# Finished node tiles normed and stored inside the edge loop, and the second norm's u kept in the product's own bank

## The edit

Inside the loop, in rounds 2 to 24, the engines take in two finished node tiles per round: ScalarE copies two tiles of acc to held (k = 2), TensorE takes off the mean with a matmul into the bank ps_t[0] (k = 3), VectorE does the statistics (k = 4 and 5), ScalarE the square root (k = 6), VectorE the reciprocal and ScalarE two scalings and the issue of the store (k = 7). Three of the 49 tiles are left for after the loop. The bank ps_t[0] had held u of the second norm; u is now written over the second product in its own bank ps_h, and the wait before the next product into this bank is for y instead of u. The rounds 1 and 2, which were passes of the hardware loop, are written out. The general path for other target layouts keeps the old tail; it does not run on these inputs.

```diff
         def dve_scale_shift2(bank, rstds):
             for t in range(T):
-                ins = nc.vector.scalar_tensor_tensor(ps_u[:, t, :], bank[:, t, :], rstds[:, t:t + 1], beta2_bc[:],
+                ins = nc.vector.scalar_tensor_tensor(bank[:, t, :], bank[:, t, :], rstds[:, t:t + 1], beta2_bc[:],
                                                      op0=ALU.mult, op1=ALU.add)
...
-        def dve_leaky2(slot):
-            return nc.vector.tensor_tensor(y[:, slot, :, :], ps_u, u_low[:], ALU.max)
+        def dve_leaky2(slot, bank):
+            return nc.vector.tensor_tensor(y[:, slot, :, :], bank[:], u_low[:], ALU.max)
...
# rounds
-            step(0, {q: q + 1 for q in ahead}, {0: 1, -1: 0})
-            with eng.Fori(1, R) as r:
+            for r in range(3):
+                step(r, {q: r * B + q + 1 for q in ahead}, {0: r + 1, -1: r})
+            with eng.Fori(3, R) as r:
...
# TensorE
                         if live(r, k, 6):
                             g6 = Back(counts, turns, k, 6)
-                            pe.wait_ge(u_ready[g6.place], g6.count)
+                            pe.wait_ge(y_ready[g6.place], g6.count)
                         pe.wait_ge(z_ready[g.place], g.count)
                         pe_second_product(g.buf, ps_h[g.buf]).then_inc(h_ready[g.place], 1)
...
+                    if k == 3 and pair(r):
+                        pe.wait_ge(node_held, r - 1)
+                        if not isinstance(r, int) or r > 2:
+                            pe.wait_ge(fin_ready, r - 2)
+                        for j in range(2):
+                            mm = nc.tensor.matmul(ps_f[:, j, :], held[:, j, :], less_mean[:], start=True, stop=True)
+                        mm.then_inc(fT_ready, 1)
...
# ScalarE, at the end of a step
                         act.wait_ge(u_ready[g5.place], g5.count)
-                        act_low2().then_inc(low_ready[g5.place], 1)
+                        act_low2(ps_h[g5.buf]).then_inc(low_ready[g5.place], 1)
+                    if k == 2 and pair(r):
+
+                        act.wait_ge(acc_done, r * 2)
+                        if not isinstance(r, int) or r > 2:
+                            act.wait_ge(fT_ready, r - 2)
+                        nc.scalar.copy(held[:].rearrange("p j c -> p (j c)"),
+                                       acc[:, bass.ds(r * (2 * P) + (MARGIN - 4 * P), 2 * P)]).then_inc(node_held, 1)
+                    if k == 6 and pair(r):
+                        act.wait_ge(mvf_ready, r - 1)
+                        nc.scalar.activation(stdf[:, 0, 0:2], mvf[:, 0, 0:2, 1], ACT.Sqrt,
+                                             bias=eps_col[:, 0:1]).then_inc(stdf_ready, 1)
+                    if k == 7 and pair(r):
+                        act.wait_ge(rstdf_ready, r - 1)
+                        if not isinstance(r, int) or r > 2:
+                            act.wait_ge(out2_done, (r - 2) * 16)
+                        for j in range(2):
+                            ins = nc.scalar.activation(fin2[:, j, :], ps_f[:, j, :], ACT.Copy,
+                                                       scale=rstdf[:, 0, j:j + 1])
+                        ins.then_inc(fin_ready, 1)
+                        act.wait_ge(fin_ready, r - 1)
+                        act.dma_start(out[bass.ds(r * (2 * P) - 4 * P, 2 * P)].rearrange("(t p) c -> p t c", p=P),
+                                      fin2[:]).then_inc(out2_done, 16)
...
# VectorE, ahead of y
+                    if k == 4 and pair(r):
+                        dve.wait_ge(fT_ready, r - 1)
+                        for j in range(2):
+                            ins = nc.vector.bn_stats(stf[:, 0, j, :], ps_f[:, j, :])
+                        ins.then_inc(stf_ready, 1)
+                    if k == 5 and pair(r):
+                        for j in range(2):
+                            ins = nc.vector.bn_aggr(mvf[:, 0, j, :], stf[:, 0, j, :])
+                        ins.then_inc(mvf_ready, 1)
+                    if k == 7 and pair(r):
+                        dve.wait_ge(stdf_ready, r - 1)
+                        nc.vector.reciprocal(rstdf[:, 0, 0:2], stdf[:, 0, 0:2]).then_inc(rstdf_ready, 1)
+                    if norm2:
                         dve.wait_ge(low_ready[g5.place], g5.count)
-                        dve_leaky2(g5.place).then_inc(y_ready[g5.place], 1)
+                        dve_leaky2(g5.place, ps_h[g5.buf]).then_inc(y_ready[g5.place], 1)
```

More of the change, by code:

```diff
@@ L133, in gnn_layer @@
         dst_max = sb("dst_max", [S, J], F32)
-        miss = sb("miss", [S, 3, J], F32)
+        miss = sb("miss", [S, 4, J], F32)
+        first_col = sb("first_col", [S, 1], F32)
         base_col = sb("base_col", [S, 1], F32)
@@ L171, in gnn_layer @@
         seg_wide = x_all[:, 4 * NB:4 * NB + 4 * T, :].rearrange("p (t n) c -> p t (n c)", n=4)
+        held = sb("held", [P, 2, P], F32)
+        fin2 = sb("fin2", [P, 2, C], F32)
+        fin3 = sb("fin3", [P, NN - 2 * (R - 1), C], F32)
         stf = sb("stf", [P, 2, 4, 6], F32)
@@ L187, in gnn_layer @@
         wide_banks = ps_c + ps_h
-        ps_u = ps_t[0][:].rearrange("p (t c) -> p t c", t=T)
+        ps_l = ps_t[0][:].rearrange("p (t c) -> p t c", t=T)
+        ps_f = ps_t[0][:, 0:2 * C].rearrange("p (t c) -> p t c", t=2)
         iota_ps = ps_t[1][:, 0:W]
@@ L268, in gnn_layer @@
         sums_done = sem("sums_done")
+        node_held = sem("node_held")
+        out2_done = sem("out2_done")
         fT_ready = sem("fT_ready")
@@ L293, in gnn_layer, with pair @@
         LAST = (G + 6) // K
+        LATE = 2 * (R - 1)
+        assert 0 < NN - LATE <= 4 and R > 4
+        def pair(r):
+            return not isinstance(r, int) or 2 <= r <= R
         def rounds(eng, step):
@@ L312, in both_paths @@
             eng.wait_ge(base_ok, 1)
-            misses = eng.value_load(base_i[0:1, S:S + 1], min_val=0, max_val=3 * G)
+            misses = eng.value_load(base_i[0:1, S:S + 1], min_val=0, max_val=4 * G)
             with eng.If(misses == 0):
@@ L333, in act_high1, with act_low2 @@
                                         scale=g1_col[:, 0:1])
-        def act_low2():
-            return nc.scalar.activation(u_low[:], ps_u, ACT.Copy, scale=SLOPE)
+        def act_low2(bank):
+            return nc.scalar.activation(u_low[:], bank[:], ACT.Copy, scale=SLOPE)
         def pe_source_rows(bank, slot):
@@ L473, in general, with fast @@
                 table_stored()
[L475 to L487, removed]
+                for n in range(NQ):
+                    m = batch(n)
+                    full = m if 4 * n + m < NN or NL == P else m - 1
+                    sp.wait_ge(fin_ready, n + 1)
+                    if full:
+                        sp.dma_start(out[4 * n * P:(4 * n + full) * P].rearrange("(t p) c -> p t c", p=P),
+                                     fin[:, n % NB, 0:full, :]).then_inc(out_done[n % NB], 16)
+                    if full < m:
+                        sp.dma_start(out[(NN - 1) * P:N], fin[0:NL, n % NB, full, :]).then_inc(out_done[n % NB], 16)
+                for q in range(NB):
+                    sp.wait_ge(out_done[q], 16 * outs(NQ, q))
+            def fast():
+                rounds(sp, step)
+                full = NN - LATE if NL == P else NN - LATE - 1
+                sp.wait_ge(fin_ready, R)
+                sp.dma_start(out[LATE * P:(LATE + full) * P].rearrange("(t p) c -> p t c", p=P),
+                             fin3[:, 0:full, :]).then_inc(out_done[0], 16)
+                if NL < P:
+                    sp.dma_start(out[(NN - 1) * P:N], fin3[0:NL, full, :]).then_inc(out_done[0], 16)
+                sp.wait_ge(out_done[0], 16 * (1 + (NL < P)))
+            both_paths(sp, fast, general)
         @block.gpsimd
@@ L520, in _ @@
             nc.gpsimd.iota(node_row[:].rearrange("p (w q) -> p w q", q=3), [[1, GW], [0, 3]], base=0,
-                           channel_multiplier=0, allow_small_or_imprecise_dtypes=True).then_inc(const_ok, 1)
+                           channel_multiplier=0, allow_small_or_imprecise_dtypes=True)
+            nc.gpsimd.iota(first_col[:], [[0, 1]], base=MARGIN - P, channel_multiplier=P,
+                           allow_small_or_imprecise_dtypes=True).then_inc(const_ok, 1)
             for q in range(NB):
@@ L676, in general @@
                     act.wait_ge(gen["u"], n)
[L677 to L697, removed]
+                    act_low2(ps_h[0]).then_inc(gen["low"], 1)
@@ new lines, in general @@
+                for n in range(NQ + 1):
+                    if n < NQ:
+                        m = batch(n)
+                        act.wait_ge(mvf_ready, n + 1)
+                        nc.scalar.activation(stdf[:, n % 2, 0:m], mvf[:, n % 2, 0:m, 1], ACT.Sqrt,
+                                             bias=eps_col[:, 0:1]).then_inc(stdf_ready, 1)
+                    if n >= 1:
+                        o = n - 1
+                        q = o % 2
+                        m = batch(o)
```

(88 more changed lines are left out.)

## The program it belongs to

```python
def layer_norm(h, g, b):
    m = mean(h); v = mean((h - m) ** 2)
    return (h - m) * rsqrt(v + EPS) * g + b

ef = concatenate([x[src], x[dst]], axis=1)
h = leaky_relu(layer_norm(ef @ w1 + b1, g1, be1), 0.2)
h = leaky_relu(layer_norm(h @ w2 + b2, g2, be2), 0.2)
h = h * edge_weight[:, None]
out = segment_sum(h, dst, N)
x = layernorm(x + out)            # no scale, no shift
```

## Where the time went without the edit

| | us |
|---|---|
| profiled execution | 1086.18 |
| its span | 1084.4 |
| DVE busy | 934.9 (86%) |
| PE busy | 831.2 (77%) |
| ACT busy | 758.3 (70%) |
| POOL busy | 750.7 (69%) |
| chain that ended last: POOL | 63% of the span |
| chain that ended last: issue | 23% of the span |
| gathers (L526), 784 of them | 743.8 busy, 949 ns each, 279.5 idle before them as issue |

### Its profile

How to read it: one execution, slowest core, us unless ns; L and a number is a source line. 1 busy time by engine, 2 the same in 40 slices (tenths; PEclk the granted TensorE clock), 3 DMA queues, 4 the chain that set the end, 5 groups by cost and what they waited for, 6 DMA issues and landing times.

```text
span 1084.4 us, 23961 instructions
## 1 busy us (share of the span) xinstructions
PE 831.2 (77%) x5674; PEld 659.0 (61%) x5674; DVE 934.9 (86%) x2819; ACT 758.3 (70%) x3843; POOL 750.7 (69%) x812
## 2 busy tenths in 40 slices
PE   4557888888877777777777777777778777777775
PEld 4545666666666665666656566666666656666565
DVE  3655899999998898889889888888988898898886
ACT  2436688778877777776767777777777767777665
POOL 2176777777777777777777777777777777777710
PEclk9767899999999999999999999999999999999988
DMA  7674333333333333333323333333333333333204
GB/s 187 179 204 123 87 91 88 89 89 87 80 87 88 79 86 89 82 82 89 88 76 89 89 81 84 89 85 80 89 87 81 86 87 87 80 87 89 54 16 119
DMA packets 110781, 100.59 MB, mean 93 GB/s; under 512 B 57614, under 2 KB 85771, under 8 KB 110712
## 3 DMA queue, kind: packets, MB, share of 16 engines
q0 software_dynamic: 25184, 51.63, 19.4%
q1 hardware_dynamic: 85504, 48.33, 16.7%
q10 hardware_dynamic: 72, 0.40, 0.2%
HBM read 88.25 MB, written 11.63 MB: 92 GB/s over the span
## 4 chain that ended last, share of the span: by engine, by line
POOL 63%; issue 23%; SPq 3%; DVE 3%; PE 3%; DMA 1%; ACT 1%; POOLq 1%; DVEq 0%; ACTq 0%
POOL a_src L526 63%; SPq L390 1%; SPq L400 1%; PE ps_h L729 1%; DMA dst_table<-tab_dst 1%; ACT x_all L695 1%; PE ps_c L729 0%; SPq L468 0%; DVE tab_rest L901 0%; POOLq L539 0%; DVE tab_dst L907 0%; PE ps_c L857 0%; DVE ps_t L362 0%; DMA src_table<-tab_src 0%; DMA a_src<-src_table,idx_slot 0%
## 5 line engine op out<-in xcount | busy, mean ns | idle before, releaser
L526 POOL DMA_INDIRECT a_src<-src_table,idx_slot x784 | 743.8, 949 | 285.3 <-issue 279.5
L322 ACT ACTIVATE junk<-ps_c 128x128 bf16<-128x128 f32 x784 | 206.4, 278 | 243.9 <-PE ps_c L809 242.7
L339 PE MATMUL ps_c<-a_src,ident 128*128 128x512 f32 x392 | 217.4, 637 | 124.7 <-DMA a_src<-src_table,idx_slot 118.4
L362 DVE SCALAR_TENSOR_TENSOR ps_t<-ps_h,rstd,beta_bc 128x128 f32<-128x128 f32 x784 | 220.8, 349 | 0.1
L349 PEld LDWEIGHTS ps_h<-mid,z 128*128 128x128 f32 x1568 | 210.5, 195 | 7.7
L1048 DVE TENSOR_SCALAR seg<-ps_t,dst_rel,ew_all 128x64 f32<-128x64 f32 x784 | 213.3, 332 | 0.0
L322 ACT ACTIVATE junk<-ps_h 128x128 bf16<-128x128 f32 x784 | 211.5, 316 | 0.0
L349 PE MATMUL ps_h<-mid,z 128*128 128x128 f32 x1568 | 211.2, 279 | 0.0
L821 PE MATMUL ps_o<-seg,y 128*128 128x64 f32 x1568 | 207.9, 276 | 3.0 <-DVE y L367 3.0
L322 ACT ACTIVATION_READ_ACCUMULATOR junk<-ps_h 128x1 f32 x784 | 194.8, 250 | 0.0
L821 PEld LDWEIGHTS ps_o<-seg,y 128*128 128x128 f32 x1568 | 191.2, 192 | 3.5 <-DVE y L367 3.5
(11 more groups left out here) (143 smaller groups left out, 564.8 us busy)
## 6 DMA issues: line engine op xcount, KB each, us to landing
dst_bc<-dst_dram SPq DMA_DIRECT2D x98, 252.0 KB
a_src<-src_table,idx_slot POOLq DMA_INDIRECT x784
win<-dst_table SPq DMA_DIRECT2D x196, 31.5 KB
dst_table<-tab_dst SPq DMA_DIRECT2D x12, 384.0 KB, 2.9
src_table<-tab_src SPq DMA_DIRECT2D x12, 256.0 KB, 3.3
out<-x_all SPq DMA_DIRECT2D x12, 256.0 KB, 2.4
x_all<-in_x SPq DMA_DIRECT2D x3, 768.0 KB, 11.3
idx_slot<-src_idx SPq DMA_DIRECT2D x98, 4.0 KB
```

The source lines that it names most:

```text
L322: ins = nc.scalar.activation(junk[:, which, junk_buf, t, :], bank[:, t, :], ACT.Square, accum_out=sums[:, t:t + 1])
L339: nc.tensor.matmul(bank[:], ident[:], a_src[:, slot, :, :], start=True, stop=True)
L362: ins = nc.vector.scalar_tensor_tensor(ps_u[:, t, :], bank[:, t, :], rstds[:, t:t + 1], beta2_bc[:], op0=ALU.mult, op1=ALU.add)
L526: nc.gpsimd.indirect_dma_start(out=dest, out_offset=None, in_=table, in_offset=bass.IndirectOffsetOnAxis(ap=index, axis=0)).then_inc(done, 16)
```

## Expected

The prediction took GpSimd's gathers to bound the kernel before, and a slower ring through the wait for y afterwards. Ring +75 to 95 us, less 21 us of tail, made it 54 to 74 us slower: 1144 us, range 1098 to 1172 us.

## Timing with the edit

The kernel now needs 8.6% more time.

The changed kernel takes 1180.6 us (1177.3 to 1181.0, four runs) against 1086.0 us for the kernel before: a ratio of 1.0864, 95% interval 1.0839 to 1.0889. It is slower by 94.6 us, and 8.6 us above the upper end of the range. An execution over 1.5% above the fastest of its kernel is left out of a ratio; one was, of 1145.2 us, where the node work is run with u in its own bank.

What follows compares the result with a forecast made beforehand.

Steps and rivals of the forecast that it cites:

- What bounds the loop before: Middle of the loop: groups of 512 edges take 4.94 us each, the pace of the gathers on GpSimd.
- The tail: After the last accumulate: 29.5 us serial tail shrinks to an estimated 8 us for three tiles, about 21 us off.
- The wait for y closes a ring: TensorE's second product waits for VectorE's y: a one-step ring of 5.30 us, above 4.94 us, costing 75 to 95 us.
- The node work: In the loop: VectorE and ScalarE get about 1 and 2 us more per eight-group round, some landing on the ring.
- The rival outcome: TensorE's order leaves room for the late product, gathers keep 4.94 us, only the shorter tail shows: about 1065 us; faster 0.12.

## Review

### Why the direction was right and the size was not

The main cause of the 94.6 us is two additions to a loop that had been paced by its gathers, of about equal weight. One is TensorE's wait for y before the second product. The other is the store that ScalarE waits for and issues between the work of two groups. Without the store the changed kernel took 1130.0 us instead of 1180.6 us. With the wait for u restored (and without the small matmul that takes off the mean, for which no bank was free), and the store left in, it took 1125.3 us, and with neither wait nor store 1071.6 us, less than the 1086.0 us of before.

From 1086.0 us the sum is +37 us for the wait (measured alone), −16.5 us for the shorter tail (read from the traces), +24 us for the rest of the node work beside that wait, and +51 us for the store. The 24 us are what is left up to the 1130.0 us of the kernel without the store; its rounds agree, with 41.6 us instead of the 40.6 us of the wait alone, 23 times. Where the wait is for u, the same rest is nearly hidden by the gathers. How the 24 us divide between the small matmul and the other operations was not tried.

- **What bounds the loop before: right.** GpSimd issued a gather every 1.25 us, 5.00 us a group, and the engines behind it had slack. The steady pace is 5.00 us and not 4.94 us: the average from 200 to 1000 us still held a part where the engines caught up with gathers made ahead (84 source matmuls in the first 200 us of that stretch, 80 in each later 200).
- **The tail: right in kind, the saving too large.** 8 us were estimated for the three tiles left; from the last addition to acc, at 1170.1 us, to the end it takes 8.5 us. The old tail had been read as 29.5 us, from 1055 us on, but the last addition to acc ran at 1059.4 us: it took 25.0 us, and 16.5 us came off where 21 us had been credited.
- **The wait for y closes a ring: right in kind, too large in size.** The forecast was a ring of 5.30 us within one step. Measured, it takes 4.85 us: 2.40 us from the start of the product to ScalarE's squares, where 2.74 us had been added up, because the matmul with source rows starts 0.15 us before the end of the product's row, and its weight load before that. The ring that binds runs over two steps, through squares, square root, reciprocal and VectorE's whole step, and takes 10.2 us, 5.10 us a step. With the wait for y alone, u in its separate bank and the old tail, the kernel took 1122.9 us, 37 us more than before, where the forecast had charged the ring with 75 to 95 us. In-place writing added nothing: with it, 1121.4 us.
- **How the wait costs: missed.** A ring of 5.10 us is only 0.1 us slower than the gathers. But a loop that is never faster than its gathers can't work off the eight groups gathered ahead. With the wait alone the gathers ended 5 us later, and the last sum came 52 us after the last gather instead of 22.5 us. The first 48 steps took 22.7 us more than before, while the kernel before was catching up, and the 147 after them 14.5 us more. About 8 us of the sum are an estimate for the clock, which fell in five steps that then took 1.6 us longer.
- **The node work: this step failed.** It was put at "about 1 and 2 us more work per round" on two engines, "some of which lands on this ring", and got no term in the sum. It costs 74 us beside the wait for y: 51 us for the store and 24 us for the rest. Measured, the end of a round takes steps of 7.20 and 6.40 us where the kernel before takes about 10.0 us for two. ScalarE stands idle for 0.97 us between the scalings and the next squares, waiting for its own scalings and issuing the store (0.38 us). VectorE then waits 2.67 us and TensorE 2.40 us. TensorE had been busy for 0.92 us of 4.2 us, and its granted clock was 0.58 for the next 4 us, which made the stretch from product to squares 1.6 us longer. With the same store issued by SyncE the kernel took 1130.3 us, with no store 1130.0 us: the bytes cost nothing that can be measured, the place in ScalarE's order 50 us. About half of it is the gap itself and half the clock, which fell in 22 rounds with the store and in seven without it.
- **The errors partly cancelled.** The forecast was +75 to +95 us for the ring and −21 us for the tail. Measured were +37 us, −16.5 us and +74 us for the node work that had no term, and the 1144 us still came out 37 us too low. The rival outcome, 1065 us with only the shorter tail showing, needed both the wait for u and no store on ScalarE; that kernel, which left 46 tiles unwritten and the matmul with less_mean out, took 1071.6 us.

The granted clock was 0.99, then 0.58, then 1.00 in three stretches of about 4 us, and TensorE had been busy for 0.92 us in the first. That the clock follows TensorE's pauses is how the Trainium skill reads it too ("TensorE: Matmul & The Clock Gate", HAM oscillation — how this bites in real kernels): waits between bursts of matmuls put the clock back to half rate, and the next burst starts slow. The trace agrees. In the page's example the wait is for a DMA; here TensorE waited for ScalarE and VectorE.

The issue on ScalarE's queue took 0.38 us, and the next squares started 0.42 us after it. The Trainium skill ("Perfetto Trace Analysis", DMA Instruction — HWDGE (DVE, Sync)) states that the issuing sequencer is free for its next instruction only after the descriptors are generated. The trace agrees: no squares start during the issue.

### What to carry to other kernels

Before a buffer is shared, ask which later instruction must now wait for its last reader, and follow that wait round through every in-order engine, over one step and over two; then compare the longest ring with the pace of the present bottleneck, and with the pace needed to catch up with what was loaded ahead. Put a store that waits for fresh results in the queue of an engine with time to spare: the same store cost 50 us on ScalarE and nothing measurable on SyncE. A pause on TensorE costs twice when its clock falls after it, so small gaps that meet in one place are dearer than their sum.

### What the runs showed of the hardware that was not expected

- The granted clock fell in a loop with TensorE about 70% busy, once a round, for about 4 us (0.58), after 4.2 us with 0.92 us of work. With a pause of 1.27 us instead of 2.40 us it fell in seven rounds of 23. With the wait for y alone it fell five times between 240 and 960 us; in the kernel before it never did.
- With u in its own bank and the store on ScalarE, the mean granted clock was lower (0.89 to 0.90 against 0.935 to 0.945), and the time spread over 1120 to 1135 us. Without the store too it was lower with the wait for u than with the wait for y: 0.930 to 0.950 against 0.962 to 0.965. What set it lower was not tried.
- Writing the second norm's u over its own input in PSUM takes 350 ns for 128x128, as from bank to bank (349 ns).
